# Graph attention with residual and layer norm: converting and adding DMAs, byte masks stored by head, and a separate mask for the last head's second kind of edge

**Profile.** One profiled execution on the slowest core, in us unless ns is written; L12 is line 12 of the kernel. 1 busy time (PEld: TensorE's weight loads), 2 busy tenths in 40 slices (PEclk: granted clock), 3 DMA queues, 4 the chain that ended last, 5 costly groups with the idle time before them and its releaser, 6 DMA issues.

```text
span 246.7 us, 11552 instructions; the slowest of 8 cores (244.8 to 246.7 us)
## 1 busy us (share of the span) xinstructions
PE 223.1 (90%) x5335; PEld 217.2 (88%) x5335; DVE 228.9 (93%) x314; ACT 212.9 (86%) x199; POOL 19.8 (8%) x39
## 2 busy tenths in 40 slices
PE   0799884999999999999999999999999999996950
PEld 0648784999999999999999999999999999995940
DVE  1679999999999999999999999999999999995893
ACT  2078999998999999999999999999999999995011
POOL 1000005920000000000000000000000000002341
PEclk9999998999999999999999999999999999999996
DMA  5994666465656565566656656565666655500011
GB/s 93 282 327 98 206 210 212 146 173 173 180 176 179 169 187 173 184 185 181 197 168 181 176 179 175 171 175 173 177 175 181 175 175 172 164 3 3 3 47 43
DMA packets 13265, 39.75 MB, mean 161 GB/s; under 512 B 1568, under 2 KB 4000, under 8 KB 13216
## 3 DMA queue, kind: packets, MB, share of 16 engines
q1 hardware_dynamic: 12928, 39.00, 53.6%
q10 hardware_dynamic: 288, 0.00, 0.1%
HBM read 38.47 MB, written 0.52 MB: 158 GB/s over the span
## 4 chain that ended last, share of the span: by engine, by line
ACT 73%; DVE 8%; issue 7%; PE 6%; DMA 3%; SPq 0%; POOLq 0%; ACTq 0%; POOL 0%; DVEq 0%
ACT masks L421 67%; ACT feat L428 4%; PE ps L352 3%; DMA adj_f<-in_xT 3%; PE ps L340 2%; ACT hs L434 2%; DVE val L527 1%; DVE stats L651 1%; DVE hs L625 1%; DVE hs L628 1%; DVE hs L638 1%; DVE hs L648 1%; PE ps L372 1%; DVE hs L621 1%; ACT L456 1%
## 5 line engine op out<-in xcount | busy, mean ns | idle before, releaser
L372 PE MATMUL ps<-feat,masks 128*128 128x66 f16 x4096 | 194.1, 194 | 5.6 <-DVE feat L534 3.5
L372 PEld LDWEIGHTS ps<-feat,masks 128*128 128x128 fp8e4 x4096 | 179.9, 98 | 6.2 <-issue 3.7
L421 ACT ACTIVATE masks<-d_rows,s_all 128x1024 fp8e4<-128x1024 f32 x133 | 177.7, 1460 | 0.1
L376 PE MATMUL ps<-feat,adj_f 128*128 128x132 f16 x1024 | 145.1, 223 | 0.0
L499 DVE TENSOR_SCALAR masks<-d_rows,s_all 128x1024 fp8e4<-128x1024 f32 x123 | 97.0, 835 | 0.4 <-ACT d_rows L442 0.4
L523 DVE TENSOR_TENSOR masks<-masks,adj_f 128x1024 f32<-128x1024 f32 x64 | 76.8, 1202 | 1.3 <-issue 1.3
L376 PEld LDWEIGHTS ps<-feat,adj_f 128*128 128x128 fp8e4 x1024 | 66.4, 98 | 0.0
L340 PE MATMUL ps<-w_ext,adj_f 128*128 128x136 f32 x128 | 18.2, 303 | 3.3 <-DMA adj_f<-in_xT 1.7
L340 PEld LDWEIGHTS ps<-w_ext,adj_f 128*128 128x128 f32 x128 | 17.0, 208 | 4.0 <-DMA adj_f<-in_xT 2.0
L527 DVE TENSOR_TENSOR val<-hs,wgt_n 128x1024 f32<-128x1024 f32 x16 | 19.4, 1219 | 0.0
L534 DVE TENSOR_TENSOR feat<-val,feat 128x1024 f16<-128x1024 f32 x16 | 19.4, 1218 | 0.0
(11 more groups left out here) (61 smaller groups left out, 46.6 us busy)
## 6 DMA issues: line engine op xcount, KB each, us to landing
adj_f<-in_adj SPq DMA_DIRECT2D x64, 512.0 KB, 3.7
adj_f<-in_xT SPq DMA_DIRECT2D x8, 512.0 KB, 10.5
xb<-in_x_own SPq DMA_DIRECT2D x1, 512.0 KB, 6.5
out_rows<-hs SPq DMA_DIRECT2D x4, 128.0 KB, 1.8
w_nat<-in_w_nat SPq DMA_DIRECT2D x1, 64.0 KB, 2.5
w_ext<-in_w_t SPq DMA_DIRECT2D x1, 64.0 KB, 3.0
bias_rows<-in_bias SPq DMA_DIRECT2D x1, 64.0 KB, 7.5
att<-in_att_src ACTq DMA_DIRECT2D x1, 0.5 KB, 2.7
```

Source lines behind the costliest of these rows:

```text
L372: pe.matmul(ps[:, t, h * HALF:(h + 1) * HALF], m_f8[:, slot, nodes, h], feat[:, jt, h, level * HALF:(level + 1) * HALF], start=jt == 0 and ...
L376: mm = pe.matmul(ps[:, t, ALONE:SUMS], a_f8[:, slot, nodes, 3], by_level[:, jt, level, 1, :, :], start=False, stop=jt == NT - 1 and level ...
L421: op = act.activation(m_f8[:, i % RING, :, h], d_rows[:, h, :], ACT.Sigmoid, bias=s_all[:, i, h:h + 1], saturate=False)
```

**Old kernel.**

- time, median of 3 runs: 248.79 us (248.61 to 249.26)
- the profiled execution's own time: 248.41 us
- its span (slowest of 8 cores): 246.7 us (cores 244.8 to 246.7)
- PE, PEld busy: 223.1 us (90%), 217.2 us (88%)
- DVE, ACT busy: 228.9 us (93%), 212.9 us (86%)
- POOL busy: 19.8 us (8%)
- granted TensorE clock, slowest core: 0.984
- HBM read: 38.47 MB

**Reference program.**

```python
h = (x @ W.T).reshape(n, 4, 32)
a_src, a_dst = (h * att_src).sum(-1), (h * att_dst).sum(-1)
C = a_src[None] + a_dst[:, None]
tau = adj.T[..., None] * exp(maximum(0.2 * C, C))
z = einsum('mnh,nhf->mhf', adj.T[..., None] * tau / tau.sum(1), h)
out = layernorm(x + z.reshape(n, 128) + bias)      # over the 128 features
```

**Patch.** Adjacency is loaded by GpSimd's queue and converted on the way to one byte per edge. Masks are stored head by head, so each is 1024 bytes side by side. The minimum on float32 words is replaced by bitwise operations on 32-bit words of four bytes. The last head gets a mask of its own for its second kind of edge ("not mask, and edge"), so that its two kinds need no product over all edges; three heads share that product. From the fifth piece on, the high part is written by a converting DMA, its sign is turned on VectorE, and a DMA that adds puts the value onto it, which leaves the low part. Denominators are made as a column of the values, all on GpSimd. ScalarE makes more of the masks.

```diff
-ACT_HEADS = (2, 2, 2, 2, 3, 2, 2, 2)
+ACT_HEADS = (2, 3, 2, 3, 3, 2, 3, 3)
...
-        feat = sb("feat", [P, NT, HEADS, SPAN], F16)
-        adj_f = sb("adj_f", [P, RING, ND])
-        masks = sb("masks", [P, RING, ND])
+        feat = sb("feat", [P, 2, 2, NT, ROW], F16)
+        x_cols = sb("x_cols", [P, NCH, ND])
+        masks = sb("masks", [P, RING, HEADS, ND], F8)
...
+        a_f8 = x_cols[:, :, :].bitcast(F8).rearrange("p c (j n) -> p (c j) n", n=ND)
+        a_words = a_f8.bitcast(I32)
+        m_words = masks[:, :, :, :].bitcast(I32)
...
+            def load_edges(r):
+                slot = r * ROUND % RING
...
+                    gp.wait_ge(tile_used, (r + 1) * ROUND - RING)
+                gp.dma_start(a_f8[:, slot:slot + ROUND, :],
+                             adj[r * ROUND * P:(r + 1) * ROUND * P, :].rearrange("(j p) n -> p j n", p=P)
+                             ).then_inc(adj_in[slot // ROUND], 16)
+            def denominators(n):
...
+                gp.tensor_scalar(v[:, :, :, FO], wgt[:, kind, tiles, :], FEATURE_SCALE, 1.0, ALU.mult, ALU.mult).then_inc(den_ready, 1)
+            def high_by_dma(n):
+                gp.wait_ge(val_ready, n + 1)
+                gp.wait_ge(den_ready, n + 1)
+                gp.dma_start(rows(n, 0), val[:, n % VALS, :]).then_inc(high_in[n % VALS], 16)
+            def low_by_dma(n):
+                gp.wait_ge(turned, n - BY_DMA + 1)
+                gp.dma_start(rows(n, 1), val[:, n % VALS, :], accum_op=ALU.add).then_inc(low_in[n % VALS], 16)
...
+            for r in range(6, NR):
+                load_edges(r)
+                for n in pieces_at(r - LOW_LAG - 4):
+                    low_by_dma(n)
+                for n in pieces_at(r - 3):
+                    denominators(n)
+                    high_by_dma(n)
...
-                for h in range(HEADS):
+                for h in range(MERGED):
                     for level in range(2):
-                        pe.matmul(ps[:, t, h * HALF:(h + 1) * HALF], m_f8[:, slot, nodes, h],
-                                  feat[:, jt, h, level * HALF:(level + 1) * HALF],
+                        pe.matmul(both_kinds[:, t, :, h * V:(h + 1) * V], masks[:, slot, h, nodes],
+                                  by_head[:, level, :, jt, h, :],
                                   start=jt == 0 and h == 0 and level == 0, stop=False, skip_group_check=True)
+                for kind in range(2):
+                    place = kind * SECOND_KIND + SHARED
+                    pe.matmul(ps[:, t, place:place + HALF], masks[:, slot, LAST, nodes] if kind == 0 else a_f8[:, RING + slot, nodes], by_head[:, :, kind, jt, LAST, :],
+                              start=False, stop=False, skip_group_check=True)
                 for level in range(2):
-                    mm = pe.matmul(ps[:, t, ALONE:SUMS], a_f8[:, slot, nodes, 3], by_level[:, jt, level, 1, :, :],
+                    mm = pe.matmul(ps[:, t, SECOND_KIND:SECOND_KIND + SHARED], a_f8[:, slot, nodes],
+                                   feat[:, level, 1, jt, 0:SHARED],
                                    start=False, stop=jt == NT - 1 and level == 1, skip_group_check=True)
...
             for i in range(EARLY_STEPS, NT):
                 compare(i)
-                for n in pieces_at(i - HIGH_LAG):
-                    high(n)
...
-                dve.tensor_tensor(masks[:, slots, :], masks[:, slots, :], adj_f[:, slots, :], ALU.min).then_inc(masks_ready, 1)
+                dve.scalar_tensor_tensor(out=a_words[:, slice(RING + slots.start, RING + slots.stop), :], in0=m_words[:, slots, LAST, :], scalar=-1,
+                                         in1=a_words[:, slots, :], op0=ALU.bitwise_xor, op1=ALU.bitwise_and).then_inc(left_out, 1)
+                edges = a_words[:, slots, :].rearrange("p j (a w) -> p j a w", a=1).to_broadcast([P, ROUND, MERGED, ND // 4])
+                dve.tensor_tensor(m_words[:, slots, 0:MERGED, :], m_words[:, slots, 0:MERGED, :], edges, ALU.bitwise_and)
+                dve.wait_ge(left_out, r + 1)
+                dve.tensor_tensor(m_words[:, slots, LAST, :], m_words[:, slots, LAST, :], a_words[:, slots, :],
+                                  ALU.bitwise_and).then_inc(masks_ready, 1)
...
+            def turn(n):
+                high_landed(dve, n)
+                dve.tensor_scalar(rows(n, 1).bitcast(I32), rows(n, 0).bitcast(I32), TURN, None, ALU.bitwise_xor).then_inc(turned, 1)
...
                 for n in pieces_at(i - LOW_LAG):
-                    low(n)
+                    turn(n)
```

More of the change, by code:

```diff
@@ L10 @@
 F32 = mybir.dt.float32
+I32 = mybir.dt.int32
 F16 = mybir.dt.float16
@@ L16 @@
 NCORES = 8
-ADJ8 = 1.875
 STEEP = 2.0 ** 30
@@ L28 @@
 EARLY_STEPS = 4
-HIGH_LAG = 1
-LOW_LAG = 2
+LOW_LAG = 5
 PART = 2
@@ L45 @@
 EARLY_ROUNDS = 4
-BY_POOL = (2, 3)
-ACT_HEADS = (2, 2, 2, 2, 3, 2, 2, 2)
+AHEAD = 2
+BY_DMA = 4
+TURN = -0x7FFF8000
+ACT_HEADS = (2, 3, 2, 3, 3, 2, 3, 3)
 FIRST_HEADS = (2, 2, 1, 2, 2, 2, 2, 1)
@@ L60, in gat_resnorm @@
     HALF = 2 * V
-    SPAN = 2 * HALF
-    ALONE = HEADS * HALF
-    SUMS = ALONE + HEADS * V
+    ROW = HEADS * V
+    MERGED, LAST = HEADS - 1, HEADS - 1
+    SHARED = MERGED * V
+    FIRST_KIND = SHARED + HALF
+    SECOND_KIND = FIRST_KIND + SHARED
+    SUMS = SECOND_KIND + FIRST_KIND
     BANK = 512
@@ L67, in gat_resnorm @@
     NPART = DT // PART
-    assert K == P and HF == P and ND == CHUNK * P and HEADS == 4 and SUMS <= BANK and DT == 8
+    assert K == P and HF == P and ND == CHUNK * P and HEADS == 4 and SUMS <= BANK and DT == 8 and 2 * FIRST_KIND <= BANK
     assert NCH == 8 and HEADS * NT <= 256 and EXT <= 136
@@ L98, in gat_resnorm @@
         d_rel = sb("d_rel", [P, DT, HEADS])
-        q_own = sb("q_own", [P, DT, HEADS])
+        q_own = sb("q_own", [P, DT, HEADS + 1])
         part_max = sb("part_max", [P, HEADS + 1])
@@ L123, in gat_resnorm @@
         shift = sb("shift", [P, DT])
-        x_cols = adj_f
-        x16 = adj_f[:, :, :].bitcast(BF16).rearrange("p c (n k) -> p c n k", k=2)[:, :, :, 1]
+        a_f8 = x_cols[:, :, :].bitcast(F8).rearrange("p c (j n) -> p (c j) n", n=ND)
+        a_words = a_f8.bitcast(I32)
+        m_words = masks[:, :, :, :].bitcast(I32)
+        x16 = x_cols[:, :, :].bitcast(BF16).rearrange("p c (n k) -> p c n k", k=2)[:, :, :, 1]
         h_of = hs[:, :, 0:HF].rearrange("p t (h f) -> p t h f", h=HEADS)
@@ L130, in gat_resnorm @@
         d_of = hs[:, 0:DT, HF + HEADS:EXT]
-        wgt_s = w_rep[:, :, :].rearrange("p h (a b) -> p (h a b)", a=1).rearrange("p (k t h) -> p k t h", k=2, h=HEADS)
         hs_flat = hs[:, :, :].rearrange("p t k -> p (t k)")
-        by_head = ps[:, :, 0:ALONE].rearrange("p t (h q v) -> p t h q v", h=HEADS, q=2)
-        all_edges = ps[:, :, ALONE:SUMS]
+        first_kind = ps[:, :, 0:FIRST_KIND].rearrange("p t (h v) -> p t h v", h=HEADS + 1)
+        wanted = ps[:, :, FIRST_KIND:SECOND_KIND]
+        second_kind = ps[:, :, SECOND_KIND:SUMS]
+        both_kinds = ps[:, :, 0:2 * FIRST_KIND].rearrange("p t (q c) -> p t q c", q=2)
         y = hs_flat[:, 0:DT * HF].rearrange("p (t k) -> p t k", t=DT)
[L140 to L145, removed]
+        main_rows = hs_flat[:, DT * HF:DT * (HF + FIRST_KIND)].rearrange("p (t k) -> p t k", t=DT)
+        main = main_rows.rearrange("p t (h v) -> p t h v", h=HEADS + 1)
+        by_head = feat[:, :, :, :, :].rearrange("p l k t (h v) -> p l k t h v", h=HEADS)
         rough = ps[:, 7, 0:HEADS * NT]
@@ L178, in gat_resnorm @@
         rest_done = sem("rest_done")
-        den_done = sem("den_done")
-        den_step = sem("den_step")
-        den_by_pool = sem("den_by_pool")
+        den_ready = sem("den_ready")
+        high_in = [sem(f"high_in{k}") for k in range(VALS)]
+        turned = sem("turned")
+        low_in = [sem(f"low_in{k}") for k in range(VALS)]
         adj_in = [sem(f"adj_in{r}") for r in range(RING // ROUND)]
@@ L184, in gat_resnorm @@
         cmp_v = sem("cmp_v")
+        left_out = sem("left_out")
         masks_ready = sem("masks_ready")
@@ L215, in piece, with rows, rest_landed, high_landed @@
             return slice(n // 2 * PIECE, (n // 2 + 1) * PIECE), n % 2, val[:, n % VALS, :].rearrange(
[L216 to L220, removed]
+                "p (t h v) -> p t h v", t=PIECE, h=HEADS)
+        def rows(n, level):
+            return feat[:, level, n % 2, n // 2 * PIECE:(n // 2 + 1) * PIECE, :].rearrange("p t k -> p (t k)")
+        def rest_landed(engine, n):
+            if n < BY_DMA:
+                engine.wait_ge(rest_done, n + 1)
+            else:
+                engine.wait_ge(low_in[n % VALS], 16 * ((n - BY_DMA) // VALS + 1))
+        def high_landed(engine, n):
+            engine.wait_ge(high_in[n % VALS], 16 * ((n - BY_DMA) // VALS + 1))
         def pieces_at(i):
-            n = i // 4 + 2
-            return (n,) if i >= 8 and i % 4 == 0 and n < NPIECE else ()
+            n = i // 4 + 3
+            return (n,) if i >= 4 and i % 4 == 0 and n < NPIECE else ()
```

(88 more changed lines are left out.)

2 lines of the change are left out of this document (1 added, 1 removed).

**Predicted.** TensorE, VectorE and ScalarE were all taken as full, each shortening to about 2.8 to 2.9 us a tile. About 2.85 instead of 3.00 us over 64 tiles saves 9.6 us, head and tail unchanged: 239.5 us, range 231 to 254.

**Effect.** Slower: a run takes 7.9% more time than it did.

The kernel takes 268.59 us (median of 4 runs, 268.28 to 270.39) beside 249.02 us for the kernel before: ratio 1.0785, interval 1.073 to 1.0841. The forecast was 239.5 us. In some executions the cores of one die show a lower granted clock than the others and take longer; the times of the experiments, the ratios and their intervals leave those out.

The account below looks back on a forecast made before the run.

Parts of the forecast that it names:

- DMA reads the same bytes at a 0.61 share; GpSimd is idle and can issue ahead: Main loop, adjacency loads: DMA share taken to stay at 0.61, with idle GpSimd issuing loads ahead; no loss counted.
- The head and the tail: Stretches outside the 64-tile main loop: claimed to stay as they are, adding nothing to the 9.6 us saved.
- A mask was to cost 1.07 us: ScalarE, main loop: masks fall from 1.33 to about 1.07 us; 2.625 masks take 2.8 to 2.9 us a tile.
- The named danger, 3.5 us a tile: ScalarE, main loop: mask's 1.33 us is for function, not stride; 28 us more, 277 us; slower overall had 0.20.
- 2.8 us a tile: TensorE, main loop: 726 columns in place of 792 per destination tile; 2.75 us by columns, about 2.8 expected.
- VectorE's sum: VectorE, main loop: comparisons, masking, multiply and exclusive or sum to 3.0 us a tile, about 2.8 with overlap.
- the loop's forecast of 2.85 us a tile: Main loop, 64 source tiles: 2.85 us a tile in place of 3.00, saving 0.15x64=9.6 us.
- The converting or adding DMA that is too slow: Main loop: such a DMA outlasting a tile's time would act like the ScalarE danger (277 us); slower overall had 0.20.

**Why the prediction was wrong.**

The forecast was 239.5 us, faster; measured were 268.59 us against 249.02 us, 7.9% slower.

- **The main cause: TensorE starved for its own instructions, because the DMA engines that bring them had become too busy.** Instructions come in 16 KB packets over the same DMA engines as the data, about one in 5 us. With the mean DMA share of the loop at 0.86 instead of 0.58 TensorE stood still for 22.8 us where the program has no wait, and in all 21 stalls it resumed 1.1 to 1.6 us after an instruction packet had ended. With the changed kernel's new feature DMAs (24 transfers that write the features' high part and add the value for the low part) and every second adjacency load cut to an eighth of their bytes, and the work of the compute engines kept, the stalls fell to 0.3 us (at most 3.5 us on any core) and the span from 267.7 to 240.9 us. In the other direction, 24 converting DMAs added to the kernel before, 35 us of work for all 16 engines, gave it such stalls, 6.4 us, and a ratio of 1.0361.
- **The new work is the feature DMAs, 43 us of all 16 engines, but they are not the whole of it.** With them alone cut to an eighth the kernel took 255.52 us and still had 14.7 us of stalls: 13 of the 19.6 us of loss are theirs. Which property of the rest of the change keeps the other stalls (the loads on GpSimd's queue, their conversion, TensorE using up its instructions faster) is not shown apart.
- **The step that failed** was "DMA reads the same bytes at a 0.61 share; GpSimd is idle and can issue ahead". It counted the adjacency alone. That costs about what it did (117 us of all 16 engines, packets of 0.228 us, before 0.221 us); the 24 feature DMAs were priced for VectorE and ScalarE, which they relieve, and not for the DMA engines: 24x1.79=43 us, which over the 160 us from 60 to 220 us is most of the step from 0.58 to 0.86. And it took a share below one for harmless, looking only at whether data would be there in time. Data was: TensorE waited 0.5 us for masks.
- **The clock made it dearer.** After the four longest stalls (1.9 to 3.3 us) the granted clock was at its lower level (1.2 GHz) for some microseconds: mean 0.91 from 60 to 140 us, about 7 us lost, against 1.00 with both cuts. It did not fall after every stall of that size: it stayed at 1.00 after the one of 2.0 us in the kernel before with 24 more DMAs.
- **The head and the tail did not stay as they were.** The loop's first matmul started at 41.73 us, before at 40.91 us. GpSimd's closing DRAIN grew from 0.81 to 8.02 us in the kernel with 88 DMAs of its own, and ended the kernel 4.5 us later; division and norm took 0.8 us more.
- **ScalarE was right.** A mask was to cost 1.07 us once its bytes lie side by side, and took 1.07 us of busy time in place of 1.33. The named danger, 3.5 us a tile because the price belonged to the function, did not come.
- **TensorE was right.** 2.8 us a tile were forecast; 0.34x8 is about 2.75 us, what the columns alone gave.
- **VectorE's sum was too low, and that did not matter much.** Forecast were 3.0 us of instructions a tile. The masking took 1.79 us and not 1.5: it is three instructions, and from their times (256 words take 0.42 us, 768 take 0.95) each has an estimated 0.16 us that do not depend on its length. The exclusive or took 0.43 and not 0.6 us, a comparison 0.73 and not 0.78. With the multiply these are 1.00+1.79+0.30+0.11=3.2 us. Neighbours overlap, so that with both cuts the loop still ran at 2.82 us a tile, with VectorE busy all through from 60 to 140 us and TensorE waiting 3.1 us for its masks.
- **So the loop's forecast of 2.85 us a tile held once DMA was out of the way:** 2.82 us with both cuts, and the first division 11.1 us earlier than before, against 9.6 forecast (by which the sum is 239.2 us and not 239.5). The converting or adding DMA that is too slow had been named as a danger, but as one that takes longer than a tile's time; one feature DMA takes 1.79 us of all engines, less than a tile. It hurt through the instructions, which the forecast did not count among what DMA carries.
- **The account of the 21 us of span:** 22.8 us of stalls and 7.2 us of clock, 15.4 us back from TensorE's shorter tiles (0.0315 us x 488 destination tiles up to the first division), 0.8 us in the head, 0.8 and 4.5 us behind the loop: 20.7 us. That it comes so near is in part luck: a stall costs more than its idle time (the destination tile with the 3.03 us stall took 3.62 us in place of 0.34), and TensorE's last waits for masks, 2.1 us in the kernel before, are not in it.

Why packets came late is shown only in part. The trace records when an instruction packet ran, not when it was asked for. In the kernel before TensorE came to the first matmul of a packet 1.9 us or more after the packet had ended, in the middle 2.9 us, where a stall ends 1.1 to 1.6 us after: there was little to spare, and TensorE now uses up a packet in 4.4 us in place of 4.8. Bursts count beside the mean share: in the 2 us before an awaited packet started, the median DMA share over the eight cores was 0.98, against 0.79 before the other packets from 43 to 222 us, and with both cuts 0.93 against 0.53. The Trainium skill, DMA: Bandwidth & Descriptors, Queues, rings and completion order, says that a DMA engine takes turns between its queues a packet at a time, of some 9 to 17 descriptors. Taking a row as one descriptor, with the 0.2 us for each row measured here, an estimate from that page is 1.8 to 3.4 us for one turn, the size of the longest stalls; no run here varied the packets. It is also open why two kernels differ: with the features at an eighth the share is 0.73 and the stalls are 14.7 us, while the kernel before with 24 more DMAs has 6.4 us at 0.78. In the first all adjacency loads are converting ones on GpSimd's queue and TensorE uses up its instructions faster, in the second neither. Moving the float32 loads to GpSimd's queue alone gave 0.9 to 2.9 us of stalls on the eight cores; no run here changed the conversion alone.

**What to carry to other kernels.**

Price a DMA for the DMA engines too when it takes over a compute engine's work, and don't take a share under one for free: here 5335 matmuls, each written out in the program, needed 41 packets of instructions over the same engines. TensorE idle time put down to issue, at lines where the program has no wait, with a high DMA share, is this case; compare it with the instruction queue's packets. To tell a gain on the engines from a loss to DMA, cut the bytes of the transfers and leave all instructions in place; such a kernel computes wrong values, but it takes the time of the compute engines' work.

**What the runs showed that was not expected.**

- TensorE stalled for instructions for 6.4 to 22.8 us at mean DMA shares of 0.67 to 0.86, and for 0.0 to 0.4 us at 0.58 with the loads on the hardware queue. The 155 stalls of the changed kernel's eight cores stand at 32 places of the program, 128 matmuls or a multiple apart.
- GpSimd's closing DRAIN took 0.81, 2.79, 6.06 and 8.02 us after 0, 24, 64 and 88 DMAs of its own.
- A sigmoid over 128x1024 elements written as single bytes took 1.33 us of busy time with a stride of four bytes and 1.07 us with none; VectorE's comparison took 0.78 and 0.73 us.
- A converting load of 1024-byte rows from 4096 bytes took the DMA engines as long for each row (0.228 us) as the plain load of 4096 bytes (0.221 us).
